# Reordering convolutions, residual sums and stores across three engines in a fused conv kernel

## The chip, the cores and the metric

The kernel runs on one core of a Trainium2 chip. The metric is device time in microseconds (us). Each time is one execution; a kernel's time is the median of its runs.

## The reference, cut to what matters

The input x is (4, 64, 32, 32) in float32: 4 images, 64 channels, 32 by 32 pixels. Four blocks follow one another.

```
# block 0: spatial attention, then two 1x1 convolutions that are added
scores = einsum('bci,bcj->bij', c_, b_); A = softmax(scores, axis=1)
e = x + alpha * einsum('bcj,bkj->bck', d_, A);  y1 = conv1x1(e, wd1) + conv1x1(e, wd2)
# block 1: two 3x3 convolutions with 3-bit weights, batch statistics over all images, residual
out = relu(batchnorm(conv3x3(y1, q(w1))))
y3 = relu(batchnorm(conv3x3(out, q(w2))) + y1)
# block 2: two 3x3 convolutions with 4-bit weights and two taps masked, activations rounded to 4 bits
out = act_quant(bn_eval(conv3x3(y3, wq1)))
x4 = act_quant(bn_eval(conv3x3(out, wq2)) + y3)
# block 3: 1x1 bottleneck, batch statistics, box filters, batch statistics, residual
h = relu(bn_train(einsum('oc,bchw->bohw', w1, x4)))
return relu(x4 + bn_train(box_conv(h)))
```

A batch normalisation needs the statistics of all four images before any image can be normalised. That makes the end of each convolution of block 1 a point where the engines hand over to one another.

## The kernel before, in words

Each image is held as 128 partitions (64 channels times even and odd pixel columns) by 512 elements. `img` holds the four images with borders as two parts: part 0 is the value rounded to TensorE's reduced format and part 1 is what the rounding left. The four 3x3 convolutions are numbered k = 0 to 3 and each accumulates one image b in one PSUM bank, `BANKS[k % 2][b]`. For one image and part there are three main taps (L388, full 128 rows) and side taps (L398 and L401), which use 64 rows each. A side call handles two images together: one in the lower 64 rows and one in the upper, so that the two matmuls of a pair run beside each other. Two side calls with the images swapped finish a pair of images, and only the second call counts `conv_done[k]` up. Side calls have 6 pairs of matmuls for k = 0 and 1, 4 pairs for k = 2 and 2 pairs for k = 3. k = 3 has only part 0.

Every engine works through its own list in the order in which it is written, and semaphores make it wait. There is no planner. The lists in question are these.

- TensorE. For k = 0 the main taps of images 0 and 1 are placed among the last `values` calls of attention; then come the main taps of images 2 and 3 and `all_sides`. k = 1 has the main taps of all four images and then `all_sides`, so that images 0 and 1 are counted done only near the end. `average` (L443) issues 4 filling matmuls, waits for the statistics of VectorE, averages them and issues 9 or 15 more filling matmuls (`keep_busy`, L441). k = 2 and 3 run as pairs of images (`convolve_pair`): pair (0, 1) is finished before pair (2, 3) starts. Then come `bottleneck` (L506, 3 matmuls of an image, result in one bank for all images) and `residuals` (L499, 32 small transposing matmuls a call, two calls per image). The last `bottleneck` counts `h_raw`, 3 filling matmuls follow, and the next average waits for VectorE.
- VectorE. `link_stats(k, b)` (L935) takes the statistics of one image once it is counted done. After conv 1's image 0 come `tanh_weights(3)` and `inner_normalisation` and then the other images. `normalisation` turns the averages into scale and bias. `add_residual(b)` (L954) writes the sum to `tmp`, `low_part(2, b)` (L793) writes part 1 of the image, `round_inner(b)` (L961, L963) rounds the result of conv 2 and writes the image for conv 3, and `outer(b)` (L970 to L973) rounds the result of conv 3 and counts `xi_ready`.
- ScalarE. `outer_out(b)` writes part 0 of image b and then `y3`; `inner(b)` evacuates conv 2 to `tmp`; `scaled(b)` prepares the residual for `outer(b)`. All are recorded under L590. In the kernel before, all four `outer_out` come ahead of the first `inner`, and all four `round_inner` come ahead of the first `outer` on VectorE. `tmp` has one buffer for each image.

Of the kernel before, what the change touches and what calls it, by code (L numbers as in the profile page):

```python
# [25 lines left out]
ACT = mybir.ActivationFunctionType  # L26
AX = mybir.AxisListType

NB, C, H, W = 4, 64, 32, 32
S2 = W // 2  # L30
HW = H * W
HALF = H * S2
JT = HW // 128
# [26 lines left out]
BANKS = ((6, 4, 5, 0), (7, 1, 2, 3))  # L60
# [28 lines left out]
def build(nc, x, wa, wconv, par, cst, out):  # L89
# [6 lines left out]
    act_after = {u: by_act[n] for n, u in enumerate(uses)}  # L96
    slot_of = {u: n % 3 for n, u in enumerate(uses)}

    with ExitStack() as ctx:
        def sb(name, shape, dt=F32):  # L100
            return ctx.enter_context(nc.sbuf_tensor(name, [128] + shape, dt))
# [79 lines left out]
        cols_blk = sb("cols_blk", [C, NB, W])  # L181
        y2 = sb("y2", [NB, HALF])
        y3 = sb("y3", [NB, HALF])
        tmp = sb("tmp", [NB, HALF])
        tmpo = sb("tmpo", [2, HALF])
        x15 = sb("x15", [NB, HALF])
        q_in = sb("q_in", [2, HALF], BF16)
# [87 lines left out]
        def _(pe):  # L275
# [75 lines left out]
            def values(g):  # L351
                b, t = divmod(g, JT)
                y = ps[:, 6 + b % 2, :]
                if g == 0:
                    mm(y, wds[:], xd[:, b, :], start=True, stop=False)
                pe.wait_ge(dz_ready, g + 1)
                for p in range(2):
                    last = mm(y[64 * p:64 * p + 64, :], dz[:, g % 4, :], probs[:, g % 3, 512 * p:512 * p + 512],  # L358
                              start=False, stop=t == JT - 1)
                last.then_inc(pv_done, 1)  # L360
# [23 lines left out]
            def main_taps(k, b, part, begin=True):  # L384

                arrived(k, b, part)
                for kh in range(3):
                    mm(ps[:, BANKS[k % 2][b], :], wq[:, k, kh, :], image(part, b, kh),  # L388
                       start=begin and part == kh == 0, stop=False)

            def side_taps(k, even, odd, begin=False, stop=False):

                n, down = (3, 0) if k < 2 else (2, 1)
                last = (1 if k < 3 else 0, n - 1)
                for part in range(last[0] + 1):
                    for a in range(n):
                        end = stop and (part, a) == last
                        o = mm(ps[:, BANKS[k % 2][odd], :], wq[64:128, k, 3 + a, :],  # L398
                               image(part, odd, a + down, -1, slice(64, 128)),
                               start=begin and part == a == 0, stop=end)  # L400
                        e = mm(ps[:, BANKS[k % 2][even], :], wq[0:64, k, 3 + a, :],  # L401
                               image(part, even, a, 1, slice(0, 64)), start=False, stop=end)
                done = conv_done[k] if stop else sides_done
                o.then_inc(done, 1)
                e.then_inc(done, 1)
# [3 lines left out]
            def swap_images():  # L409

                swaps[0] += 2
                pe.wait_ge(sides_done, swaps[0])

            def convolve(k, b, begin=True):
                main_taps(k, b, 0, begin)
                main_taps(k, b, 1, begin)

            def all_sides(k):
                side_taps(k, 0, 1)
                side_taps(k, 2, 3)  # L420
                swap_images()
                side_taps(k, 1, 0, stop=True)
                swap_images()
                side_taps(k, 3, 2, stop=True)

            def convolve_rest(k):
                side_taps(k, 0, 1)
                convolve(k, 2)
# [9 lines left out]
            def keep_busy(n, bank):  # L438

                for _ in range(n):  # L440
                    mm(ps[:, bank, :], ident_bf[:], spin[:], start=True, stop=True)  # L441
# [13 lines left out]
            pe.wait_ge(id_ready, 1)  # L455
            pe.wait_ge(gen[0], NB - 1)
            main_taps(0, 0, 0)
            main_taps(0, 0, 1)
            values(NB * JT - 2)
            pe.wait_ge(act_step, act_after[("S", NB * JT - 3)])  # L460
            main_taps(0, 1, 0)
            main_taps(0, 1, 1)
            values(NB * JT - 1)
            convolve(0, 2)
            pe.wait_ge(act_step, act_after[("S", NB * JT - 2)])
            convolve(0, 3)
            all_sides(0)
            average(0)
            pe.wait_ge(wq_ready[1], 5)
            for b in range(NB):  # L470
                convolve(1, b)
            all_sides(1)
            average(1)
            def convolve_pair(k, a, b):
                for i in (a, b):
                    main_taps(k, i, 0)
                    if k < 3:
                        main_taps(k, i, 1)
                side_taps(k, a, b)
                swap_images()  # L480
                side_taps(k, b, a, stop=True)

            pe.wait_ge(wq_ready[2], 7)
            convolve_pair(2, 0, 1)
            convolve_pair(2, 2, 3)
            pe.wait_ge(wq_ready[3], 7)
            convolve_pair(3, 0, 1)
            convolve_pair(3, 2, 3)


            pe.wait_ge(wp_ready, 1)
# [11 lines left out]
            def bottleneck(b):  # L503
                pe.wait_ge(xi_ready, b + 1)
                for i in range(3):
                    last = mm(ps[32 * b:32 * b + 32, H_BANK, :], wp[:, i, :], xi[:, b, :], start=i == 0, stop=i == 2)  # L506
                return last

            def residuals(b, h):

                for s in range(8 * h, 8 * h + 8):
                    last = residual(b, s)
                last.then_inc(xt_ready, 1)

            bottleneck(0)
            residuals(0, 0)
            residuals(0, 1)
            bottleneck(1)
            residuals(1, 0)
            bottleneck(2)  # L520
            residuals(1, 1)
            bottleneck(3).then_inc(h_raw, 1)
            keep_busy(3, BANKS[0][3])
            pe.wait_ge(h_mv, 1)
            mm(ps[:, AVG_BANK, 0:2], consts[:, K_AVG8:K_AVG8 + 128], hmv[:], start=True, stop=True).then_inc(h_avg, 1)
            keep_busy(3, BANKS[0][3])
# [59 lines left out]
        def _(act):  # L586
            act.dma_start(wbc[:], wa[:, 0:256 + HEAD]).then_inc(wa_in, 16)

            def run(o, i, f, **kw):
                return nc.scalar.activation(o, i, f, **kw)  # L590
# [17 lines left out]
            def image_out(k, b, src, func, **kw):  # L608

                run(image(0, b), as_rows(src), func, **kw).then_inc(hi_done, 1)  # L610
                run(y_of[k][:, b, :], src, func, **kw).then_inc(gen[k], 1)
# [50 lines left out]
            def inner(b):  # L662

                act.wait_ge(conv_done[2], b + 1)
                act.wait_ge(gen[2], b + 1)
                run(tmp[:, b, :], ps[:, BANKS[0][b], :], ACT.Relu, bias=ev_bias[:, 0:1], scale=ev_scale[:, 0:1])\
                    .then_inc(q_relu, 1)

            def outer_out(b):

                act.wait_ge(sum_ready, b + 1)
                image_out(2, b, tmp[:, b, :], ACT.Relu, bias=bn_b[:, 1:2])

            def scaled(b):

                act.wait_ge(gen[2], b + 1)
                run(x15[:, b, :], y3[:, b, :], ACT.Identity, bias=ev_bias[:, 1:2], scale=LEVELS)\
                    .then_inc(x15_ready, 1)

            for b in range(NB):  # L680
                outer_out(b)
            scaled(0)
            inner(0)
            inner(1)
            scaled(1)
            scaled(2)
            inner(2)
            inner(3)
            scaled(3)


            def x_out(b):
# [38 lines left out]
        def _(dve):  # L731
# [57 lines left out]
            def low_part(k, b):  # L789

                dve.wait_ge(hi_done, NB * k + b + 1)
                dve.wait_ge(gen[k], b + 1)
                V.tensor_tensor(image(1, b), as_rows(y_of[k][:, b, :]), image(0, b).bitcast(F32), ALU.subtract)\  # L793
                    .then_inc(lo_done, 1)
# [156 lines left out]
            normalisation(1)  # L951

            def add_residual(b):
                V.scalar_tensor_tensor(tmp[:, b, :], ps[:, BANKS[1][b], :], bn_a[:, 1:2], y1[:, b, :],  # L954
                                       ALU.mult, ALU.add).then_inc(sum_ready, 1)

            def round_inner(b):
                v = tmp[:, b, :]
                dve.wait_ge(q_relu, b + 1)

                V.tensor_scalar(q_in[:, b % 2, :], v, MAGIC, MAGIC, ALU.add, ALU.subtract).then_inc(q_int, 1)  # L961
                dve.wait_ge(q_int, b + 1)
                V.tensor_scalar(image(0, b), as_rows(q_in[:, b % 2, :]), LEVELS, None, ALU.min).then_inc(q_ready, 1)  # L963
# [10 lines left out]

            add_residual(0)
            add_residual(1)
            add_residual(2)
            low_part(2, 0)
            add_residual(3)
            low_part(2, 1)  # L980
            low_part(2, 2)
            low_part(2, 3)
            for b in range(NB):
                round_inner(b)
            for b in range(NB):
                outer(b)


            dve.wait_ge(h_raw, 1)
# [200 lines left out]
```

## Time and profile before

| What | Value |
|---|---|
| Median of 3 runs | 178.96 us (178.52 to 179.26) |
| The profiled execution's own time | 178.52 us |
| Its span | 176.7 us |
| Mean granted TensorE clock | 0.954 of full speed |
| TensorE busy | 154.5 us, 87% |
| VectorE busy | 109.8 us, 62% |
| ScalarE busy | 88.8 us, 50% |
| Chain that ended last, by engine | PE 64%, DVE 21%, issue 7%, ACT 4% |

PE is TensorE, DVE is VectorE, ACT is ScalarE. The span is what the profiler saw of the program; 1.8 us of the time lie around it. The granted clock is 1.00 at TensorE's upper level (2.4 GHz) and 0.50 at its lower one (1.2 GHz). The chain that ended last is followed back from the last instruction, at each step to what released it, so its parts are on the path that sets the end.

### The profile page before, as it was taken

Reading aid. Unit: us, or ns where it says so; the run is one execution under the profiler, and the core shown is the slowest. Engines: PE = TensorE matmul, PEld = TensorE weight load, DVE = VectorE, ACT = ScalarE, POOL = GpSimd, SP = SyncE. Lnnn points to the kernel's source line nnn. Section 1 sums busy time; section 2 is a strip of 40 time slices with the busy share of each in tenths; the row PEclk is TensorE's granted clock in tenths of the full one; section 3 lists DMA queues with packets and bytes.
Section 4 is the critical chain, followed back from the end, with each engine's and each line's share of the span. In section 5 each row is a group of like instructions: output and inputs, shape, how many; then the busy total and the mean of one; then the engine's idle time right before and its main releaser. Section 6 shows DMA issues by size and latency. Waiting matters only on the chain.

```text
span 176.7 us, 2910 instructions
## 1 busy us (share of the span) xinstructions
PE 154.5 (87%) x1107; PEld 74.7 (42%) x1107; DVE 109.8 (62%) x269; ACT 88.8 (50%) x143; POOL 48.4 (27%) x95
## 2 busy tenths in 40 slices
PE   7988999989989999999999879937999999999500
PEld 1253423242222422223378357803556566689400
DVE  1286568987787889998152736287813395224592
ACT  3336265767476766576260099901925402462063
POOL 6010499999999930000040000000000000000000
PEclk9999999999999999999999999995799999999955
DMA  3593000000000000000000000000000000000014
GB/s 90 132 316 155 4 0 0 2 2 0 0 6 0 0 0 0 4 0 0 0 0 0 2 4 0 0 0 0 0 4 0 0 0 4 4 0 4 0 61 178
DMA packets 1885, 4.28 MB, mean 24 GB/s; under 512 B 208, under 2 KB 592, under 8 KB 1744
## 3 DMA queue, kind: packets, MB, share of 16 engines
q1 hardware_dynamic: 1728, 3.97, 6.7%
q8 instruction: 8, 0.13, 0.3%
q10 hardware_dynamic: 144, 0.13, 0.3%
q14 instruction: 5, 0.04, 0.1%
HBM read 3.06 MB, written 1.05 MB: 23 GB/s over the span
## 4 chain that ended last, share of the span: by engine, by line
PE 64%; DVE 21%; issue 7%; ACT 4%; DMA 2%; DVEq 0%; ACTq 0%
PE ps L388 12%; PE ps L358 11%; PE ps L347 11%; PE ps L398 9%; DVE nmax L872 6%; PE ps L441 4%; DVE st L935 2%; PE ps L550 2%; DMA wbc<-wa 2%; PE ps L499 2%; DVE dz L786 2%; PE ps L321 2%; PE ps L559 2%; PE ps L310 2%; PE ps L401 1%
## 5 line engine op out<-in xcount | busy, mean ns | idle before, releaser
L590 ACT ACTIVATE probs<-ps,nmax 128x1024 f32<-128x1024 f32 x32 | 35.6, 1114 | 28.8 <-DVE nmax L872 28.2
L872 DVE TENSOR_REDUCE nmax<-ps 128x1 f32<-128x1024 f32 x32 | 39.0, 1220 | 9.7 <-PE ps L347 9.4
L358 PE MATMUL ps<-probs,dz 128*64 128x512 f32 x128 | 33.0, 615 | 1.2 <-DVE dz L786 0.9
L347 PE MATMUL ps<-c,b 64*128 64x512 f32 x128 | 32.1, 614 | 1.0 <-ACT probs L590 1.0
L388 PE MATMUL ps<-img,wq 128*128 128x512 f32 x84 | 23.1, 420 | 1.0 <-ACT img L590 0.5
L398 PE MATMUL ps<-img,wq 64*128 64x512 f32 x72 | 20.2, 418 | 0.4
L401 PE MATMUL ps<-img,wq 64*128 64x512 f32 x72 | 20.3, 420 | 0.0
L388 PEld LDWEIGHTS ps<-img,wq 128*128 128x128 f32 x84 | 15.2, 189 | 9.4 <-issue 3.8
L347 PEld LDWEIGHTS ps<-c,b 64*128 64x128 f32 x128 | 10.9, 186 | 19.1 <-ACT probs L590 8.7
L358 PEld LDWEIGHTS ps<-probs,dz 128*64 128x64 f32 x128 | 6.6, 135 | 24.7 <-DVE dz L786 12.4
L398 PEld LDWEIGHTS ps<-img,wq 64*128 64x128 f32 x72 | 12.6, 185 | 6.5 <-issue 2.3
L793 DVE TENSOR_TENSOR img<-y,img 128x512 fp32r<-128x512 f32 x12 | 8.8, 730 | 9.2 <-ACT y L590 9.2
L1071 POOL TENSOR_TENSOR box_t<-parm,consts 128x256 f32<-128x256 f32 x24 | 14.4, 634 | 0.0
L441 PE MATMUL ps<-spin,ident_bf 128*128 128x512 bf16 x43 | 13.3, 454 | 0.0
L401 PEld LDWEIGHTS ps<-img,wq 64*128 64x128 f32 x72 | 12.7, 186 | 0.3
L786 DVE TENSOR_SCALAR dz<-d,rz 128x64 f32<-128x64 f32 x32 | 11.4, 355 | 1.1
L590 ACT ACTIVATE box_t<-ps 128x512 f32<-128x512 f32 x8 | 4.8, 600 | 11.7 <-PE ps L499 7.5
L935 DVE BATCH_NORM_STATS2 st<-ps 128x6 f32<-128x512 f32 x8 | 5.6, 698 | 8.0 <-PE ps L401 7.7
L590 ACT ACTIVATE bn_rstd<-bn_recip 128x1 f32<-128x1 f32 x2 | 0.4, 203 | 17.0 <-DVE bn_recip L913 17.0
L1077 POOL TENSOR_SCALAR box_t<-box_t 128x256 f32<-128x256 f32 x24 | 8.8, 401 | 0.3
L590 ACT ACTIVATE cols_blk<-box_t,consts 128x2048 f32<-128x2048 f32 x4 | 7.7, 2036 | 0.0
L441 PEld LDWEIGHTS ps<-spin,ident_bf 128*128 128x128 bf16 x43 | 4.6, 121 | 6.4 <-issue 4.7
(160 smaller groups left out, 197.8 us busy)
## 6 DMA issues: line engine op xcount, KB each, us to landing
wraw<-wconv SPq DMA_DIRECT2D x1, 1152.0 KB, 9.1
xd<-x SPq DMA_DIRECT2D x4, 256.0 KB, 5.5
out<-box_t SPq DMA_DIRECT2D x4, 256.0 KB, 2.3
consts<-cst SPq DMA_DIRECT2D x1, 322.0 KB, 5.4
wdd<-wa SPq DMA_DIRECT2D x1, 192.0 KB, 2.4
parm<-par SPq DMA_DIRECT2D x1, 163.0 KB, 2.4
wbc<-wa ACTq DMA_DIRECT2D x1, 131.0 KB, 4.1
```

Of the source, the lines that this page charges most:

```text
L347: last = mm(o[:, 512 * p:512 * p + 512], b32[across, b % 2, j], c32[across, b % 2, :], start=True, stop=True)
L358: last = mm(y[64 * p:64 * p + 64, :], dz[:, g % 4, :], probs[:, g % 3, 512 * p:512 * p + 512], start=False, stop=t == JT - 1)
L388: mm(ps[:, BANKS[k % 2][b], :], wq[:, k, kh, :], image(part, b, kh), start=begin and part == kh == 0, stop=False)
L398: o = mm(ps[:, BANKS[k % 2][odd], :], wq[64:128, k, 3 + a, :], image(part, odd, a + down, -1, slice(64, 128)), start=begin and part == a = ...
L401: e = mm(ps[:, BANKS[k % 2][even], :], wq[0:64, k, 3 + a, :], image(part, even, a, 1, slice(0, 64)), start=False, stop=end)
L441: mm(ps[:, bank, :], ident_bf[:], spin[:], start=True, stop=True)
L590: return nc.scalar.activation(o, i, f, **kw)
L786: V.tensor_scalar(dz[:, g % 4, :], d32[:, b % 2, t, :], rz[:, g:g + 1], None, ALU.mult)\
L793: V.tensor_tensor(image(1, b), as_rows(y_of[k][:, b, :]), image(0, b).bitcast(F32), ALU.subtract)\
L872: V.tensor_reduce(nmax[:, i:i + 1], slot(("S", i)), AX.X, ALU.min).then_inc(max_ready, 1)
L935: link(V.bn_stats(st[:, k, b, :], ps[:, BANKS[k][b], :]))
L1071: G.tensor_tensor(edge_buf[i][:, n * W * p:n * W * (p + 1)].rearrange("q (k j) -> q k j", j=W), parm[:, offset + n * p:offset + n * (p + 1 ...
```

## The change

The arithmetic and the number of convolution matmuls stay. The order changes, in four places.

- TensorE, k = 0 to 2: main taps of images 0 and 1, then `convolve_rest`, a function that is already there: side taps (0, 1), main taps of image 2, side taps (1, 0), side taps (2, 3) as the first matmuls of image 3, main taps of image 3, side taps (3, 2). For k = 0 only one part of image 0 stands ahead of each of the last two `values` calls.
- TensorE, k = 3: pair (0, 1) as before; `bottleneck` and `residuals` of images 0 and 1 are woven between the taps of images 2 and 3. `residuals` of image 1 move behind `bottleneck(3)`, where they take the place of 3 filling matmuls; 5 filling matmuls stand ahead of `bottleneck(3)`.
- ScalarE: `tmp` has two buffers instead of four. `scaled(0)` and `inner(0)` move ahead of `outer_out(3)`, and later `inner` calls stand between `scaled` calls. `inner` waits also for `q_ready`.
- VectorE: `add_residual` of images 2 and 3 wait for `gen[2]`. `round_inner(0)` moves ahead of `low_part(2, 3)`, and `outer` calls alternate with `round_inner` calls, beginning with `outer(0)` ahead of `round_inner(2)`.

```diff
-        tmp = sb("tmp", [NB, HALF])
+        tmp = sb("tmp", [2, HALF])
...
             main_taps(0, 0, 0)
+            values(NB * JT - 2)
             main_taps(0, 0, 1)
-            values(NB * JT - 2)
-            pe.wait_ge(act_step, act_after[("S", NB * JT - 3)])
-            main_taps(0, 1, 0)
-            main_taps(0, 1, 1)
             values(NB * JT - 1)
-            convolve(0, 2)
-            pe.wait_ge(act_step, act_after[("S", NB * JT - 2)])
-            convolve(0, 3)
-            all_sides(0)
+            pe.wait_ge(act_step, act_after[("S", NB * JT - 1)])
+            convolve(0, 1)
+            convolve_rest(0)
             average(0)
             pe.wait_ge(wq_ready[1], 5)
-            for b in range(NB):
-                convolve(1, b)
-            all_sides(1)
+            convolve(1, 0)
+            convolve(1, 1)
+            convolve_rest(1)
             average(1)
...
-            convolve_pair(2, 0, 1)
-            convolve_pair(2, 2, 3)
+            convolve(2, 0)
+            convolve(2, 1)
+            convolve_rest(2)
             pe.wait_ge(wq_ready[3], 7)
-            convolve_pair(3, 0, 1)
-            convolve_pair(3, 2, 3)
+            main_taps(3, 0, 0)
+            main_taps(3, 1, 0)
+            side_taps(3, 0, 1)
+            swap_images()
+            side_taps(3, 1, 0, stop=True)
...
             bottleneck(0)
+            main_taps(3, 2, 0)
             residuals(0, 0)
+            main_taps(3, 3, 0)
+            side_taps(3, 2, 3)
             residuals(0, 1)
             bottleneck(1)
+            swap_images()
+            side_taps(3, 3, 2, stop=True)
+            bottleneck(2)
+            keep_busy(5, BANKS[0][3])
+            bottleneck(3).then_inc(h_raw, 1)
             residuals(1, 0)
-            bottleneck(2)
             residuals(1, 1)
-            bottleneck(3).then_inc(h_raw, 1)
-            keep_busy(3, BANKS[0][3])
...
                 act.wait_ge(conv_done[2], b + 1)
-                act.wait_ge(gen[2], b + 1)
-                run(tmp[:, b, :], ps[:, BANKS[0][b], :], ACT.Relu, bias=ev_bias[:, 0:1], scale=ev_scale[:, 0:1])\
+                if b < 2:
+                    act.wait_ge(gen[2], b + 3)
+                else:
+                    act.wait_ge(q_ready, b - 1)
+                run(tmp[:, b % 2, :], ps[:, BANKS[0][b], :], ACT.Relu, bias=ev_bias[:, 0:1], scale=ev_scale[:, 0:1])\
...
-            for b in range(NB):
-                outer_out(b)
+            outer_out(0)
+            outer_out(1)
+            outer_out(2)
             scaled(0)
             inner(0)
-            inner(1)
+            outer_out(3)
             scaled(1)
             scaled(2)
+            inner(1)
+            scaled(3)
             inner(2)
             inner(3)
-            scaled(3)
...
+                if b >= 2:
+                    dve.wait_ge(gen[2], b - 1)
...
             add_residual(0)
             add_residual(1)
+            low_part(2, 0)
             add_residual(2)
-            low_part(2, 0)
+            low_part(2, 1)
             add_residual(3)
-            low_part(2, 1)
             low_part(2, 2)
+            round_inner(0)
             low_part(2, 3)
-            for b in range(NB):
-                round_inner(b)
-            for b in range(NB):
-                outer(b)
+            round_inner(1)
+            outer(0)
+            round_inner(2)
+            outer(1)
+            round_inner(3)
+            outer(2)
+            outer(3)
```

## Rows read from the trace of the kernel before

**Rows 1.** Chain that ended last, attention's end to the bottleneck: start, us, what.

```profile
83.05 1.67 PE ps L388 x6
84.71 1.01 PE ps L358 x4
...
88.39 3.16 PE ps L388 x12
91.55 0.44 PE ps L398
91.99 0.24 PE ps L398
...
120.96 5.90 PE ps L441 x15
126.86 2.93 PE ps L388 x12
...
132.30 3.17 PE ps L388 x12
...
137.97 1.68 PE ps L388 x6
...
141.17 1.68 PE ps L388 x6
...
148.04 0.61 PE ps L506 x3
```

**Rows 2.** Timeline of TensorE around the averages: start, us, instruction, idle before.

```profile
99.73 2.10 PE L441 MATMUL ps<-spin,ident_bf 128*128 128x512 bf16 x9
...
120.37 0.59 PE L448 MATMUL ps<-mv,consts 128*128 128x2 f32 x2 [4.15 <-DVE mv L907]
...
149.65 0.38 PE L525 MATMUL ps<-hmv,consts 128*128 128x2 f32 x2 [0.26 <-DVE hmv L991]
...
150.85 1.23 PE L499 MATMUL ps<-ident_bf,xi 128*32 128x32 bf16 x64
```

**Rows 3.** Timeline of VectorE, same columns.

```profile
83.75 0.25 DVE L786 TENSOR_SCALAR dz<-d,rz 128x64 f32<-128x64 f32 x1
...
114.50 0.49 DVE L850 TENSOR_SCALAR wtmp<-wraw,wden 128x512 f32<-128x512 f32 x1
...
117.86 2.17 DVE L935 BATCH_NORM_STATS2 st<-ps 128x6 f32<-128x512 f32 x3
...
122.52 2.07 DVE L954 SCALAR_TENSOR_TENSOR tmp<-ps,bn_a,y 128x512 f32<-128x512 f32 x3
124.82 0.69 DVE L793 TENSOR_TENSOR img<-y,img 128x512 fp32r<-128x512 f32 x1 [0.23 <-ACT y L590]
125.43 0.74 DVE L954 SCALAR_TENSOR_TENSOR tmp<-ps,bn_a,y 128x512 f32<-128x512 f32 x1
...
133.14 0.43 DVE L961 TENSOR_SCALAR q_in<-tmp 128x512 bf16<-128x512 f32 x1 [3.95 <-ACT tmp L590]
133.60 0.43 DVE L963 TENSOR_SCALAR img<-q_in 128x512 fp32r<-128x512 bf16 x1
...
141.22 0.75 DVE L970 SCALAR_TENSOR_TENSOR tmpo<-ps,ev_scale,x 128x512 f32<-128x512 f32 x1 [0.72 <-PE ps L398]
...
142.47 0.29 DVE L973 TENSOR_SCALAR xi<-xi 128x512 bf16<-128x512 bf16 x1
```

**Rows 4.** Timeline of ScalarE, same columns.

```profile
123.38 0.72 ACT L590 ACTIVATE img<-tmp,bn_b 128x512 fp32r<-128x512 f32 x1 [1.29 <-DVE tmp L954]
...
132.33 1.45 ACT L590 ACTIVATE tmp<-ps,ev_bias,ev_scale 128x512 f32<-128x512 f32 x2 [3.32 <-PE ps L401]
```

**Rows 5.** Windows of TensorE: stretch, length, busy us, granted clock, DMA share, GB/s.

```profile
119.00:119.50 0.50, 0.00 (x0) 0.87 0.00 0
...
126.00:126.50 0.50, 0.50 (x4) 0.80 0.00 0
...
167.00:168.00 1.00, 0.11 (x1) 0.58 0.00 0
```

More of the change, by code:

```diff
@@ L416, in convolve @@
                 main_taps(k, b, 1, begin)
[L418 to L424, printed above, removed]
             def convolve_rest(k):
@@ L457, in _ @@
             main_taps(0, 0, 0)
+            values(NB * JT - 2)
             main_taps(0, 0, 1)
-            values(NB * JT - 2)
-            pe.wait_ge(act_step, act_after[("S", NB * JT - 3)])
-            main_taps(0, 1, 0)
-            main_taps(0, 1, 1)
             values(NB * JT - 1)
-            convolve(0, 2)
-            pe.wait_ge(act_step, act_after[("S", NB * JT - 2)])
-            convolve(0, 3)
-            all_sides(0)
+            pe.wait_ge(act_step, act_after[("S", NB * JT - 1)])
+            convolve(0, 1)
+            convolve_rest(0)
             average(0)
             pe.wait_ge(wq_ready[1], 5)
-            for b in range(NB):
-                convolve(1, b)
-            all_sides(1)
+            convolve(1, 0)
+            convolve(1, 1)
+            convolve_rest(1)
             average(1)
[L474 to L481, printed above, removed]
             pe.wait_ge(wq_ready[2], 7)
-            convolve_pair(2, 0, 1)
-            convolve_pair(2, 2, 3)
+            convolve(2, 0)
+            convolve(2, 1)
+            convolve_rest(2)
             pe.wait_ge(wq_ready[3], 7)
-            convolve_pair(3, 0, 1)
-            convolve_pair(3, 2, 3)
+            main_taps(3, 0, 0)
[3 more added lines that the diff above has]
+            side_taps(3, 1, 0, stop=True)
             pe.wait_ge(wp_ready, 1)
@@ L671, in outer_out @@
                 act.wait_ge(sum_ready, b + 1)
-                image_out(2, b, tmp[:, b, :], ACT.Relu, bias=bn_b[:, 1:2])
+                image_out(2, b, tmp[:, b % 2, :], ACT.Relu, bias=bn_b[:, 1:2])
             def scaled(b):
@@ L953, in add_residual @@
             def add_residual(b):
-                V.scalar_tensor_tensor(tmp[:, b, :], ps[:, BANKS[1][b], :], bn_a[:, 1:2], y1[:, b, :],
+                if b >= 2:
+                    dve.wait_ge(gen[2], b - 1)
+                V.scalar_tensor_tensor(tmp[:, b % 2, :], ps[:, BANKS[1][b], :], bn_a[:, 1:2], y1[:, b, :],
                                        ALU.mult, ALU.add).then_inc(sum_ready, 1)
             def round_inner(b):
-                v = tmp[:, b, :]
+                v = tmp[:, b % 2, :]
                 dve.wait_ge(q_relu, b + 1)
```

## The prediction

> **What bounds the kernel now.** I read the page first: TensorE is busy 87% of the span and holds 64% of the chain that ended last, so an order that leaves it idle costs time at once. Then I read the chain by time from the end of attention to the bottleneck. The convolutions lie on it almost without a gap [rows 1], with one exception. Between convs 1 and 2 TensorE has been idle 4.15 us when the average starts at 120.37 [rows 2], because VectorE still takes three images' statistics from 117.86 [rows 3], behind weight work that began at 114.50. During that idle the granted clock falls to 0.5 and comes back only at about 126.2 (119.0 to 119.5 reads 0.87, 126.0 to 126.5 reads 0.80) [rows 5], so the 15 filling matmuls take 5.90 us [rows 1] where nine took 2.10 us at full clock [rows 2]. Last I read the timelines of VectorE and ScalarE behind that point, since the change reorders exactly those lists. After conv 3 the order is plain: four `outer` on VectorE, then the last bottleneck, which ends at 148.65 (148.04 + 0.61) [rows 1].
>
> I follow the changed order instruction by instruction, with durations of these rows, on the clock of the profiled execution.
>
> **Conv 0: +0.88 us.** A main tap in a run costs 2.93 / 12 = 0.244 us. A run of 12 that follows side taps takes 3.17 us, so this switch costs 0.24 us. The first side pair behind main taps takes 0.44 and the next 0.24, so that switch costs 0.20 us [rows 1]. Six main taps are thus 1.69 us, and a side call of six pairs 1.66 us behind main taps and 1.46 behind another side call. The new order has each switch twice more than before (before: one to the sides; after: three to the sides, two back), 2 x 0.44 = 0.88 us. The values calls move up: main taps from 83.05 (three, with their switch, 0.95 us) reach 84.00, just when `dz` is written (83.75 + 0.25) [rows 1, 3], so this adds no stall. ScalarE gets the last image some 1.4 us sooner, but nobody was waiting for it. Images 0 and 1 are counted done early, which also gives nothing here: two statistics (0.74 us each) remain behind the last matmul, as before. Bounds for the mixed order, which the trace never shows for k below 2: 0 if the switches hide, 4 x 0.51, the cost of the costliest first pair of sides, if each drains; I take the measured 0.20 and 0.24.
>
> **Conv 1: again +0.88 in TensorE, but the statistics come 1.6 us earlier.** Before, TensorE ended at 115.18 (120.37 - 4.15 less four filling matmuls, 1.04). After: 115.18 + 1.76 = 116.94. Images 0 and 1 are counted done 1.46 + 1.69 + 1.66 = 4.81 us ahead of that, at 112.13. VectorE: one statistic (2.17 / 3, with its gap 0.74) to 112.87; the weight work and inner normalisation, 117.86 - 114.50 = 3.36, to 116.23; image 1 to 116.97; images 2 and 3 to 118.45. Before, this point was 117.86 + 2.19 = 120.05. TensorE's idle shrinks from 4.15 to about 0.8 us, the clock stays up, and the average takes 0.38 as at 149.65, not 0.59 [rows 2]. Everything on VectorE behind it moves up by 1.60 + 0.20 = 1.8 us. The filling matmuls take 15 x 0.217 = 3.25 us, to 122.4.
>
> **Conv 2: the 1.8 us (and a warm clock) are partly kept, then a 2.9 us stall.** `add_residual(0)` starts at 122.52 - 1.8 = 120.72. Part 0 of image 0 starts 0.86 later (123.38 - 122.52) at 121.58 and is there at 122.3; its `low_part` starts 1.44 later (124.82 - 123.38) at 123.02 and is there at 123.71 [rows 3, 4]. TensorE starts at 122.4 instead of 126.86, but with a 0.6 us hole before part 1; it has images 0 and 1 through by 125.93, the side taps (4 pairs, 1.17) by 127.10, image 2 by 128.79, side taps (1, 0) by 129.95. `add_residual(2)` now stands behind `low_part(2, 0)` and starts at 123.63 (0.61 behind it, as 124.82 and 125.43 [rows 3]), so image 2 is complete at 126.5, in time.
> Image 3 is not. `outer_out(3)` is queued on ScalarE behind `inner(0)`, and `inner(0)` waits until conv 2 has images 0 and 1 done: 129.95. ScalarE takes 0.67 us for it, part 0 of image 3 starts at 130.67, `low_part(2, 3)` 1.44 later at 132.11 and ends at 132.80. `round_inner(0)` (130.8 to 131.7) stands in front of it but is done by then. TensorE waits from 129.95 to 132.85, 2.9 us, since the side taps (2, 3) ask for both parts of image 3 and everything behind them is queued. Then 0.97 + 1.69 + 1.17 us: conv 2 ends at 136.7 instead of 137.97. Of the gain, 1.3 us are left.
> What this idle does to the clock the trace bounds from both sides. The clock fell about 3.1 us into the idle that began at 116.22, and fell at about 167.2 in a stretch with small matmuls [rows 2, 5]; an idle of 2.9 us doesn't occur in it. Low end: nothing. High end: the 3.83 us of conv 2 left run at half speed, +3.8 us; for comparison the 15 filling matmuls lost 5.90 - 3.25 = 2.65 us. I take nothing, because TensorE is dense on both sides of the idle. The Trainium skill, "TensorE: Matmul & The Clock Gate", section "HAM oscillation — how this bites in real kernels", says that idle gaps between bursts of matmuls return the engine to its half clock, and that work should be ordered without them. That speaks against this order: by it the sum would be larger by up to those 3.8 us; the trace agrees for the gap of 4.15 us.
>
> **Conv 3: 4.7 us longer.** Pair (0, 1) takes 141.17 - 137.97 = 3.20 us [rows 1], to 139.9. Before, pair (2, 3) followed at once; its images were rounded by 140.5 while VectorE had nothing else. Now `round_inner(2)` stands behind `outer(0)`, which waits for 139.9, although its input is there since about 137.4. One `outer` takes 142.47 + 0.29 - 141.22 = 1.54 us until `xi_ready`, 1.46 until the next instruction; one `round_inner` 133.60 + 0.43 - 133.14 = 0.89, and 0.81 until the next [rows 3].
> VectorE: outer(0) 139.93, round 2 141.39 to 142.28, outer(1) 142.20 to 143.74, round 3 143.66 to 144.55.
> TensorE: bottleneck(0) at 141.5 (0.61), main taps of image 2 from 142.3 (0.95) to 143.3, residuals 0.58, a wait for round 3, main taps of image 3 from 144.6 to 145.5, side taps 0.68, residuals 0.58, bottleneck(1) 0.61, side taps 0.75: 148.15. Before, this was 144.37.
> Then outer(2) and outer(3), 1.46 + 1.54: 151.2. bottleneck(2) 149.8 to 150.4, five filling matmuls (1.08) to 151.5, 0.3 us longer than needed, bottleneck(3) 0.61: 152.1. Before 148.65. From the end of conv 2 that is 15.4 instead of 10.7 us.
>
> **Behind it: +0.15.** The 64 small matmuls of image 1, 1.16 us (1.23 with the last one's end) [rows 2], stand in front of the next average, which came 149.65 - 148.65 = 1.00 us behind the bottleneck; it comes 1.16 behind now. ScalarE's `x_out(1)` comes later but ends before VectorE needs ScalarE. The rest of the chain is unchanged. Two buffers of `tmp` cost nothing beyond the waits counted.
>
> **Sum.** 152.1 - 148.65 + 0.15 = +3.6 us. The profiled execution took 178.52 us (span 176.7), which gives 182.1; the median of the runs is 0.44 us higher, which gives 182.6. I say 182.3.
>
> **Rivals.**
> - The clock falls in the 2.9 us stall of conv 2, or among the scattered matmuls of conv 3. For: the clock fell at 167.2 although TensorE had not been idle throughout [rows 5]. Against: 1.95 us of filling matmuls between two gaps around 99 kept it at 1.00. Price 1.4 to 3.8 us, mid 2.3: 184.6 us. Chance 0.18.
> - Not slower: image 3 arrives in time. Place: the side taps (2, 3) of conv 2. If its part 1 is there before 129.95, the 2.9 us go, and the 0.6 us hole with them if the low parts keep pace: 182.1 - 3.5 = 178.6 us, no change; with any better cover in conv 3 it is faster. Against: `outer_out(3)` stands behind `inner(0)` in one in-order list, and `inner(0)` waits for conv 2 itself. It decides from `outer_out(3)` starting before about 127.8. Chance 0.07.
> - The early statistics don't come: VectorE is still held by something else at 112 and conv 1's idle stays as it was, with the fallen clock. Then conv 2's first half starts some 1.8 + 0.88 us later than summed, and the cold filling matmuls cover the 0.6 us hole: 184.3 us. For: the weight work fills that stretch now [rows 3]. Against: it has 4.8 us of cover. Chance 0.05.
> - The conv 3 overlap does better: VectorE's roundings fit between, as they would if `round_inner(2)` and (3) were served ahead of `outer(0)`. Then 1.7 us go: 180.5. Chance 0.07.
>
> **Numbers.** Forecast 0.63, rivals 0.18, 0.07, 0.05, 0.07. The forecast's own range is 181.2 to 183.4; the range for 8 in 10 takes in the conv 3 rival and most of the clock's: 180.6 to 184.8. What a measurement of this kernel can tell from no change is 0.5%, 0.9 us. Slower 0.93; the rest splits over within 0.5% (0.04) and faster (0.03).
>
> **What would show it.** Right: TensorE's wait ahead of the average of conv 1 near 0.8 us with the clock at 1.00; the extra switches inside convs 0 and 1, 0.88 us in each; one wait of nearly 3 us on part 1 of image 3 (L398 waiting for L793); VectorE waiting for conv 3 with L961 behind it; h statistics 3.4 us later. Wrong: ScalarE starting `outer_out(3)` before conv 2's first pair is done; a granted clock at 0.5 inside convs 2 or 3; side and main taps alternating without the 0.2 us.

## The result and the profile after

The changed kernel takes 186.38 us at the median of 6 runs (185.24 to 187.78), the kernel before 178.54 us (177.9 to 179.26) at the median of 6. The ratio is 1.041, interval 1.037 to 1.045: 7.3 us slower. The forecast was slower, 182.3 us, range 180.6 to 184.8: the direction came, but the time lies above the range, and the forecast rise was half of the measured one. Ratios, here and below, leave out the executions that took over 1.5% longer than the fastest of the same kernel; medians take in all.

The page of the changed kernel: busy time by engine, the granted clock in 40 slices of the span (tenths), and the chain that ended last. The profiled execution took 187.32 us (span 185.5), 8.8 us more than the one of before.

```profile
PE 159.8 (86%) x1109; PEld 75.3 (41%) x1109; DVE 109.7 (59%) x269; ACT 88.9 (48%) x143; POOL 48.4 (26%) x95
...
PEclk9999999999999999999999999999759759999955
...
PE 60%; DVE 23%; issue 8%; ACT 5%; DMA 2%; DVEq 0%; ACTq 0%
```

TensorE is 5.3 us busier with two filling matmuls more, and the clock has two dips ahead of the one at the end. The timeline of TensorE after (start, us, instruction, idle before) gives the marks by which all kernels are compared below: the first main taps of conv 0, the average of conv 1 (L440), the first main taps of conv 3 and the average of block 3 (L513).

```profile
82.53 1.00 PE L388 MATMUL ps<-img,wq 128*128 128x512 f32 x3
...
118.38 0.38 PE L440 MATMUL ps<-mv,consts 128*128 128x2 f32 x2 [0.92 <-DVE mv L900]
118.62 3.40 PE L433 MATMUL ps<-spin,ident_bf 128*128 128x512 bf16 x15
...
126.95 1.74 PE L388 MATMUL ps<-img,wq 128*128 128x512 f32 x6
...
132.83 0.76 PE L398 MATMUL ps<-img,wq 64*128 64x512 f32 x1 [2.96 <-DVE img L786]
...
134.83 2.93 PE L388 MATMUL ps<-img,wq 128*128 128x512 f32 x6
...
139.43 1.73 PE L388 MATMUL ps<-img,wq 128*128 128x512 f32 x6
...
144.40 0.81 PE L489 MATMUL ps<-xi,wp 128*32 128x512 bf16 x3 [1.71 <-DVE xi L968]
...
147.36 1.65 PE L388 MATMUL ps<-img,wq 128*128 128x512 f32 x3 [0.44 <-DVE img L958]
...
158.43 0.38 PE L513 MATMUL ps<-hmv,consts 128*128 128x2 f32 x2
```

The wait ahead of L440 is 0.92 us where it was 4.15 [rows 2], and the 15 filling matmuls take 3.40 us. But the side taps (2, 3) of conv 2 wait 2.96 us for part 1 of image 3, six main taps take 2.93 us at 134.83 against 1.74 at 126.95, and three take 1.65 at 147.36 against 1.00 at 82.53. Windows of TensorE after, around these (stretch, length, busy us, granted clock, DMA share, GB/s):

```profile
131.00:132.00 1.00, 0.00 (x0) 1.00 0.00 0
132.00:133.00 1.00, 0.17 (x2) 0.59 0.00 0
133.00:134.00 1.00, 1.00 (x6) 0.50 0.00 0
...
139.00:140.00 1.00, 1.00 (x6) 0.99 0.00 0
...
144.00:145.00 1.00, 0.60 (x3) 1.00 0.00 0
145.00:146.00 1.00, 1.00 (x4) 0.92 0.00 0
146.00:147.00 1.00, 0.91 (x33) 0.50 0.00 0
```

The clock fell at about 132.2 inside the wait for image 3, and at about 145.8, while TensorE was working again after a wait of 1.7 us. The chain that ended last, through the wait for image 3 (start, us, what):

```profile
129.89 0.77 ACT tmp L578
130.66 0.61 ACT img L578
131.28 0.62 ACT y L578
...
131.99 0.70 DVE img L786
...
132.83 0.76 PE ps L398
```

The five rows are `inner(0)`, the two stores of `outer_out(3)`, `low_part(2, 3)` and the first side taps (2, 3): ScalarE's order sets the length of the wait, 2.96 us. From the timeline of VectorE after:

```profile
120.31 1.41 DVE L949 SCALAR_TENSOR_TENSOR tmp<-ps,bn_a,y 128x512 f32<-128x512 f32 x2
...
142.72 0.75 DVE L965 SCALAR_TENSOR_TENSOR tmpo<-ps,ev_scale,x 128x512 f32<-128x512 f32 x1 [8.02 <-PE ps L401]
...
144.17 0.42 DVE L956 TENSOR_SCALAR q_in<-tmp 128x512 bf16<-128x512 f32 x1
```

`add_residual(0)` starts at 120.31. `outer(0)` starts at 142.72, when VectorE has waited 8.02 us for conv 3, and `round_inner(2)` stands behind it, at 144.17.

From conv 0's first main taps to the average of block 3 it is 75.90 us after and 66.68 before (149.65 less 82.97, the latter by the timeline): +9.22. The stretch ahead of it came out 0.44 us shorter in this execution, and the rest of the kernel is as long as before.

### The profile page after: what moved, and what is told of

It reads as the page before. It is cut to its first block, busy times and chain, and to the rows that moved or that the text cites. A ratio compares the mean times of both kernels' runs of the same rounds, so it can differ in the third digit from the quotient of the medians.

```text
span 185.5 us, 2916 instructions
## 1 busy us (share of the span) xinstructions
PE 159.8 (86%) x1109; PEld 75.3 (41%) x1109; DVE 109.7 (59%) x269; ACT 88.9 (48%) x143; POOL 48.4 (26%) x95
## 4 chain that ended last, share of the span: by engine, by line
PE 60%; DVE 23%; issue 8%; ACT 5%; DMA 2%; DVEq 0%; ACTq 0%
PE ps L388 12%; PE ps L398 10%; PE ps L358 10%; PE ps L347 10%; DVE nmax L865 6%; DMA wbc<-wa 2%; PE ps L538 2%; PE ps L401 2%; DVE img L786 2%; DVE dz L779 2%; PE ps L321 2%; PE ps L547 2%; PE ps L482 2%; PE ps L310 2%; DVE st L928 2%
## 5 line engine op out<-in xcount | busy, mean ns | idle before, releaser
L388 PE MATMUL ps<-img,wq 128*128 128x512 f32 x84 | 26.7, 453 | 1.8 <-DVE img L786 0.8
L398 PE MATMUL ps<-img,wq 64*128 64x512 f32 x72 | 23.4, 457 | 3.0 <-DVE img L786 3.0
L401 PE MATMUL ps<-img,wq 64*128 64x512 f32 x72 | 23.4, 457 | 0.0
L388 PEld LDWEIGHTS ps<-img,wq 128*128 128x128 f32 x84 | 15.7, 203 | 12.6 <-issue 6.9
L398 PEld LDWEIGHTS ps<-img,wq 64*128 64x128 f32 x72 | 13.7, 207 | 11.4 <-issue 9.0
L401 PEld LDWEIGHTS ps<-img,wq 64*128 64x128 f32 x72 | 13.7, 207 | 0.5
L965 DVE SCALAR_TENSOR_TENSOR tmpo<-ps,ev_scale,x 128x512 f32<-128x512 f32 x4 | 3.0, 748 | 13.8 <-PE ps L401 8.0
L433 PE MATMUL ps<-spin,ident_bf 128*128 128x512 bf16 x45 | 11.1, 380 | 0.0
```

## The experiments

**Filling the waits of the changed order.** No wait is taken away; filling matmuls hold the clock.

```diff
+                if k == 2:
+                    pe.wait_ge(sum_ready, 4)
+                    keep_busy(12, BANKS[1][3])
                 arrived(k, 3, 0)
...
+            keep_busy(7, BANKS[0][1])
             bottleneck(0)
...
+            keep_busy(3, BANKS[0][1])
             main_taps(3, 3, 0)
...
+            keep_busy(6, BANKS[0][1])
             bottleneck(2)
```

> The changed order, with filling matmuls in TensorE's waits: 12 ahead of the side taps (2, 3) of conv 2, and 7, 3 and 6 ahead of bottleneck(0), the main taps of image 3 and bottleneck(2) in conv 3. No wait of the order is shortened. Theory (the unforeseen part is the fallen clock: about 3.2 us in conv 2 and 2.1 us in conv 3): the granted clock stays at 1.00 from 100 to 172 us and the time is 186.4 - 5.3 = 181 to 182.5 us. Rival (the waits themselves are longer than summed, the clock only follows): 185.5 to 187 us.

Measured: 183.22 us at the median against 177.84 of before, ratio 1.031 (1.027 to 1.036). Against the whole change (1.041) that is a gain although 28 matmuls were added. It lies above the 181 to 182.5 us expected and below the rival's 185.5 to 187. In its trace the clock reads 1.00 through convs 2 and 3. Its timeline of TensorE:

```profile
88.67 1.00 PE L388 MATMUL ps<-img,wq 128*128 128x512 f32 x3
...
138.98 0.47 PE L398 MATMUL ps<-img,wq 64*128 64x512 f32 x1 [0.28 <-DVE img L792]
...
142.99 1.74 PE L388 MATMUL ps<-img,wq 128*128 128x512 f32 x6
...
159.96 0.39 PE L519 MATMUL ps<-hmv,consts 128*128 128x2 f32 x2
```

From first to last it is 71.29 us, 4.6 less than the 75.90 after, and nothing but the filling differs. (What precedes the stretch took 6 us longer in this execution.) The side taps of image 3 start 50.31 us behind the first row, after 50.30 (132.83 - 82.53): the filling neither delays them nor hastens image 3. From them to conv 3 it is 4.01 us, after 6.60 (139.43 - 132.83), so the first fall costs 2.6 us. Conv 3 to the average of block 3 is 16.97 us, after 19.00 (158.43 - 139.43), so the second costs 2.0 us.

> The changed order with only the 12 filling matmuls in the wait of conv 2. Theory: conv 2 ends 3.2 us sooner, 183.2 us if the clock still falls among the scattered matmuls of conv 3, about 181 to 182 us if that fall was bound to the first one. Rival (clock not the cause): 186.4 us, no change.

Measured: 184.83 us, ratio 1.039 (1.032 to 1.045). In its trace the clock is 1.00 through conv 2 and falls in conv 3 just the same, at 145.9, so the second fall does not hang on the first. The interval overlaps that of the whole change; by time alone this run decides nothing.

**One part undone: image 3 stored ahead of inner(0).**

```diff
-        tmp = sb("tmp", [2, HALF])
+        tmp = sb("tmp", [NB, HALF])
...
             outer_out(2)
+            outer_out(3)
             scaled(0)
             inner(0)
-            outer_out(3)
```

> The changed order with one part undone: four buffers of tmp, outer_out(3) ahead of scaled(0) and inner(0) on ScalarE, low_part(2, 3) ahead of round_inner(0) on VectorE. Theory (image 3 comes late because its store is queued behind inner(0)): the 2.9 us wait goes and the clock doesn't fall in conv 2, so 186.4 - 2.9 - 3.2 = 180.3 us; 178.2 us if the fall in conv 3 goes too. Rival (side taps wait for VectorE's add_residual and low_part chain anyway): the wait stays over 1.5 us, over 184 us.

Measured: 181.59 us, ratio 1.019 (1.009 to 1.029): above the theory's 180.3 us and well below the rival's 184. In its trace the clock reads 1.00 through convs 2 and 3, for which the theory had 178.2; conv 0's first main taps to the average of block 3 are 68.11 us (153.85 - 85.74), 1.4 more than before. The wait is gone: in the timeline of TensorE, conv 2's last main taps follow the side taps without one.

```profile
85.74 1.00 PE L388 MATMUL ps<-img,wq 128*128 128x512 f32 x3
...
130.19 1.74 PE L388 MATMUL ps<-img,wq 128*128 128x512 f32 x6
...
134.01 1.75 PE L388 MATMUL ps<-img,wq 128*128 128x512 f32 x6
...
136.87 1.74 PE L388 MATMUL ps<-img,wq 128*128 128x512 f32 x6
```

From the first row to the last it is 51.13 us; after it was 56.90 (139.43 - 82.53) and before 54.93 (137.90 - 82.97). So the wait with its cold matmuls cost 5.8 us, and without them the first half of the change gains 3.8 us. (What precedes the stretch took 3 us longer in this execution.)

**One part undone: all roundings ahead of outer(0).**

```diff
             round_inner(1)
+            round_inner(2)
+            round_inner(3)
             outer(0)
-            round_inner(2)
             outer(1)
-            round_inner(3)
             outer(2)
```

> The changed order with round_inner(2) and round_inner(3) ahead of outer(0) on VectorE; ScalarE and TensorE as changed. Theory: VectorE's queue holds image 2's rounding back behind a wait for conv 3, worth 1.7 us, and the clock's second fall is shorter or gone: ratio to before 1.02 to 1.035 (against 1.04 for the whole change). Rival (TensorE's own list decides): no change, 1.04.

Measured: ratio 1.042 (1.032 to 1.052), no gain. Its windows of TensorE show what can have hidden a gain: behind the fall of conv 2 the clock falls twice more, the last time over the last bottlenecks.

```profile
145.00:146.00 1.00, 1.00 (x30) 0.77 0.00 0
146.00:147.00 1.00, 1.00 (x22) 0.50 0.00 0
...
152.00:153.00 1.00, 0.38 (x1) 0.68 0.00 0
153.00:154.00 1.00, 1.00 (x3) 0.50 0.00 0
```

The last two bottlenecks with the five filling matmuls between them start at 152.62 and 156.05, 3.4 us apart, after at 154.66 and 156.60, 1.9 us: the third fall costs 1.5 us.

So the same edit was run with the waits filled.

> The changed order with the roundings of images 2 and 3 ahead of outer(0) and with filling matmuls in the waits of convs 2 and 3 (12, 7, 3, 6). Theory (moving the roundings saves 1.4 us of TensorE's order, and this was eaten by a third fall of the clock when no filling stood there): the clock holds through convs 2 and 3, ratio 1.031 (filled, roundings late) less 0.7 to 1.4 us: 1.023 to 1.027. Rival (the roundings were never late enough to matter): 1.031.

Measured: ratio 1.032 (1.026 to 1.037), the same as filled with late roundings, as the rival said. The clock reads 1.00 through convs 2 and 3 here. Its timeline of TensorE:

```profile
82.58 1.00 PE L388 MATMUL ps<-img,wq 128*128 128x512 f32 x3
...
136.95 1.74 PE L388 MATMUL ps<-img,wq 128*128 128x512 f32 x6
...
153.74 0.38 PE L519 MATMUL ps<-hmv,consts 128*128 128x2 f32 x2
```

From first to last it is 71.16 us: 4.5 more than before, 4.7 less than after, and only 0.1 less than filled with late roundings (71.29). So half of what the trace lost comes back by holding the clock. What the roundings are worth this pair can hardly show: three filling matmuls stand ahead of the main taps of image 3 in both kernels, where the late rounding had made TensorE wait 0.44 us (147.36 in the timeline after), so they take up the time that an early rounding gives back.

> The changed order with both undone: image 3's store ahead of inner(0) with four buffers of tmp, and all roundings ahead of outer(0). What is left of the change is TensorE's order. Theory: 2.9 + 1.7 us and both falls of the clock go; conv 2 as early as with conv 1's new order alone, less 0.9 us, and the woven bottlenecks of conv 3 still cost some 3 us: 176 to 177.5 us at a before of 177.8, ratio 0.99 to 1.0. Rival (the woven order of TensorE is the cause by itself): 1.03.

Measured: 179.81 us, ratio 1.007 (1.003 to 1.011): a little over the 0.99 to 1.0 of the theory, far from the rival. Its timeline of TensorE gives conv 3 at full clock without filling matmuls in its waits:

```profile
133.44 1.74 PE L388 MATMUL ps<-img,wq 128*128 128x512 f32 x6
...
138.43 0.81 PE L489 MATMUL ps<-xi,wp 128*32 128x512 bf16 x3 [1.73 <-DVE xi L963]
...
149.77 0.38 PE L513 MATMUL ps<-hmv,consts 128*128 128x2 f32 x2
```

That is 16.33 us against 11.75 before (149.65 - 137.90): TensorE's woven order as a whole (the wait of 1.73 us ahead of `bottleneck(0)`, the small matmuls between the taps, the later end) costs 4.6 us, although every rounding is done in time. With the roundings late and the clock at 1.00 too, in the kernel that stores image 3 first, VectorE's timeline has `outer(2)` at

```profile
148.49 0.75 DVE L960 SCALAR_TENSOR_TENSOR tmpo<-ps,ev_scale,x 128x512 f32<-128x512 f32 x1 [3.73 <-PE ps L401]
```

which is 11.62 us behind the first main taps of conv 3 (136.87). With both orders undone it is at

```profile
144.42 0.75 DVE L960 SCALAR_TENSOR_TENSOR tmpo<-ps,ev_scale,x 128x512 f32<-128x512 f32 x1 [4.68 <-PE ps L401]
```

10.98 us behind. The late roundings cost 0.64 us. The ratios of these two kernels, 1.019 and 1.007, lie further apart than that, but their intervals overlap.

**The parts alone, on the kernel before.**

> The kernel before with TensorE's woven order of conv 3 alone; VectorE and ScalarE as before, all roundings early. Theory: conv 3's pair (2, 3) is queued behind bottleneck(0), which waits for VectorE, so the first average of block 3 comes 4.3 to 4.7 us later, more if the clock falls among the scattered matmuls: ratio 1.025 to 1.035. Rival (with the roundings early the weaving hides the bottlenecks): 1.00 or below.

The edit is the change's TensorE order for conv 3, with nothing else touched:

```diff
             convolve_pair(3, 0, 1)
-            convolve_pair(3, 2, 3)
...
             bottleneck(0)
+            main_taps(3, 2, 0)
             residuals(0, 0)
+            main_taps(3, 3, 0)
+            side_taps(3, 2, 3)
...
```

Measured: 184.42 us, ratio 1.038 (1.031 to 1.044). The theory's range ended at 1.035, with the clock named as what could add. Timeline of TensorE, then its window:

```profile
138.19 1.73 PE L388 MATMUL ps<-img,wq 128*128 128x512 f32 x6
...
143.16 1.44 PE L505 MATMUL ps<-xi,wp 128*32 128x512 bf16 x3 [1.71 <-DVE xi L977]
...
155.78 0.38 PE L529 MATMUL ps<-hmv,consts 128*128 128x2 f32 x2
```

```profile
142.00:143.00 1.00, 0.00 (x0) 1.00 0.00 0
143.00:144.00 1.00, 0.84 (x3) 0.50 0.00 0
```

From conv 3's first main taps to the average it is 17.59 us, 5.84 more than before: 4.6 for the order, as in the kernel with both orders undone, and 1.3 for the clock, which fell in a wait of 1.7 us for `outer(0)`. The kernel with both orders undone had the same wait (1.73 us) and kept its clock.

> The kernel before with TensorE's new order for conv 0 alone. Theory: 0.88 us of switches between main and side taps and nothing in return: +0.9 us, ratio 1.005. Rival (the switches hide): 1.000. Rival (the sooner store of image 3 is worth something): below 1.

Measured: ratio 1.0005 (0.996 to 1.005), inconclusive by time. In its trace the stretch from conv 0's first main taps (82.29) to the filling behind conv 0 (97.77) is 15.48 us, before 14.62 (97.59 - 82.97): the 0.86 us of switches are there.

> The kernel before with TensorE's new order for conv 1 alone (side taps between the main taps, images 0 and 1 counted done early). Theory: 0.88 us of switches in TensorE against 2.5 us sooner statistics and a clock that doesn't fall: the first part of conv 2 starts about 5 us sooner, conv 2 ends 4.4 us sooner, ratio 0.975. Rival (early statistics gave nothing): 1.005.

Measured: 174.77 us, ratio 0.979 (0.972 to 0.985). In its trace conv 3 begins 50.51 us (133.70 - 83.19) behind the first main taps, before 54.93: 4.4 us sooner, as worked out. This is the part of the change that pays, and alone it would have been a gain of 3.8 us by the ratio.

> The kernel before with 17 more filling matmuls in the 4.15 us wait behind conv 1. The statistics come as late as before; only the clock is held. Theory (the gain of earlier statistics is two gains, the wait and the clock): filling at full clock ends 2.8 us sooner, but then the image parts set conv 2's start and a hole of 0.6 us opens, so conv 2 ends 1.9 us sooner: ratio 0.989. Rival (all of the 5 us gain is the clock): 0.972. Rival (the clock costs nothing there, image parts are as late): 1.00.

The edit is `keep_busy((4, 21)[k], spare)` for `keep_busy(4, spare)` in `average`. Measured: 176.04 us, ratio 0.991 (0.988 to 0.994), as worked out. Timeline of TensorE:

```profile
119.51 3.40 PE L441 MATMUL ps<-spin,ident_bf 128*128 128x512 bf16 x15
122.93 0.99 PE L388 MATMUL ps<-img,wq 128*128 128x512 f32 x3
124.25 2.48 PE L388 MATMUL ps<-img,wq 128*128 128x512 f32 x9 [0.33 <-DVE img L793]
```

The clock is held, the hole ahead of part 1 opens, and conv 3 begins 1.9 us sooner than before (134.83 - 81.84 = 52.99 against 54.93). More needs the statistics sooner.

> The kernel before with one move on VectorE: the weight work of conv 3 and inner_normalisation go ahead of the statistics of conv 1's image 0, into VectorE's idle stretch of 4 us during conv 1. Theory (the only part of the change that pays is that the statistics of conv 1 come sooner and the clock doesn't fall there): the aggregation starts 3.3 us sooner, TensorE idles about 0.8 us, the filling matmuls run at full clock, conv 2 ends 5.2 us sooner: 173.3 us. Rival (image parts for conv 2 set its start, not the filling matmuls): 3.5 us at most, 175 us. Rival (nothing but the clock counts): 176 us.

```diff
             tanh_weights(2)
-            link_stats(1, 0)
             tanh_weights(3)
             inner_normalisation()
+            link_stats(1, 0)
             link_stats(1, 1)
```

Measured: 172.67 us against 177.84, ratio 0.974 (0.968 to 0.981), faster than both kernels. Timeline of VectorE:

```profile
109.12 0.49 DVE L850 TENSOR_SCALAR wtmp<-wraw,wden 128x512 f32<-128x512 f32 x1
...
113.18 2.90 DVE L935 BATCH_NORM_STATS2 st<-ps 128x6 f32<-128x512 f32 x4 [0.72 <-PE ps L401]
116.11 0.26 DVE L907 BATCH_NORM_AGGREGATE mv<-st 128x2 f32<-128x24 f32 x1
```

The weight work now ends 0.72 us ahead of the first statistic, in a stretch where VectorE was idle, and TensorE's order stays without extra switches. TensorE waits 0.86 us, not 4.15, and conv 3 begins 5.3 us sooner (131.99 - 82.32 = 49.67 against 54.93).

> The kernel before with the weight work ahead of conv 1's statistics (ratio 0.974 by itself) and, as in the change, the last bottleneck ahead of residuals: residuals(1, 1) move behind bottleneck(3). Theory: bottleneck(3) waited about 0.6 us behind these 32 small matmuls, so another 0.5 us goes: ratio 0.970 to 0.972. Rival (the small matmuls now stand in front of the average and cost what they gave): 0.974.

Measured: ratio 0.974 (0.969 to 0.979), no gain over the move by itself that the times can tell. The trace has it all the same. From conv 3's first main taps the last bottleneck ends 10.3 us on (142.59 - 132.25), with the weight work moved alone 10.7 (142.73 - 131.99), and the average of block 3 starts 11.34 us on (143.59) against 11.75 (143.74): 0.4 us sooner, about what the theory said. A gain of 0.4 us is smaller than the intervals of both ratios.

## Why the prediction was wrong, step by step

- **Conv 0, +0.88 us: right.** 0.86 us in the trace of that part alone, with the three main taps meeting `dz` without a stall that shows.
- **Conv 1, 1.8 us sooner on VectorE: right.** From conv 0's start to `add_residual(0)` it is 37.78 us after (120.31 - 82.53) and 39.55 before, -1.77. The wait ahead of the average was forecast at 0.8 and is 0.92 us, the clock held, the filling took 3.40.
- **Conv 2, the wait for image 3: right in cause and size.** Forecast 2.9 us, measured 2.96, and undoing ScalarE's order removed it.
- **Conv 2, "I take nothing" for the clock: the step that failed.** The clock fell in that wait. What follows the wait in conv 2 took 6.60 us where the sum had 3.83; with the clock held it takes 4.01, so the fall is worth 2.6 us. Conv 3 began 3.2 us late against the sum: +1.97 us against before instead of -1.3. My argument, that TensorE is dense on both sides of the idle, does not protect: the clock fell inside the idle, 2.3 us behind the last matmul. The upper bound given, +3.8 us, held. A granted clock of 0.5 inside conv 2 or 3 was one of the signs of being wrong that the prediction named. The Trainium skill, "TensorE: Matmul & The Clock Gate", section "HAM oscillation — how this bites in real kernels", says that idle gaps between bursts of matmuls return the engine to its half clock. The trace agrees at this gap of 2.96 us; at gaps of 1.7 us the traces go both ways.
- **Conv 3, +4.7 us: right in sum at full clock, but the clock's second fall had no term.** At full clock the order takes 16.98 us from its first main taps to the average of block 3 (image 3 stored first: 153.85 - 136.87), where the sum had 16.56. After it took 19.00: 2.0 us are the second fall. A rival priced the late roundings at 1.7 us; they cost 0.64 in the one pair of traces that can show it, which the times can't confirm. Most of the cost stands with the roundings early: the taps of images 2 and 3 stand behind `bottleneck(0)` in TensorE's own list, and that order alone, on the kernel before, gave the ratio 1.038, with 1.3 us from a fall of the clock in it.
- **The rivals.** The one with the fallen clock had 0.18 and priced one fall at 2.3 us. The clock fell twice, 2.6 and 2.0 us in the profiled execution. Conv 2 and conv 3 were named in one rival as alternatives, where they are two separate chances that add.
- **The account.** 3.6 forecast, 4.6 for the two falls, and 1.0 of small terms (0.4 ahead of and in the wait for image 3, 0.2 behind it, 0.4 in conv 3): 9.2 us, which is the +9.22 of the trace, less the 0.44 by which the stretch ahead was shorter: 8.8 us. The profiled execution is 0.9 us longer than the median. At the median the change costs 7.3 us, and filling the waits brings 0.94% or 1.7 us of it back by the ratios, where the traces say 4.6. The filled kernels are 4.9 to 5.4 us slower than before by their medians, where the traces say 4.5 to 4.6. Why the times give back less than the traces was not settled; that some executions of the changed kernel have one fall and not two would fit, but only one execution was traced.

## What to carry to other kernels

An idle stretch on TensorE has two prices, the wait and the half clock of the matmuls behind it, and the second can be as large as the first: 2.6 us beside a wait of 2.96, 2.0 us behind a wait of 1.7. A new wait of 3 us in the middle of dense matmuls should be priced with the fall, and each further wait as a chance of its own. An engine's own list decides what a wait holds up: bottlenecks that wait for another engine, put ahead of taps that are ready, delayed the average of block 3 by 4.6 us, and a store queued behind an instruction that waits for conv 2's first half made a 3 us hole in the second half. Before weaving one engine's work to hide a handover, look for idle time on the engine that is late: moving VectorE's 3.4 us of weight work into its idle stretch gave 2.6%, where the four rearrangements together lost 4.1%.

## What the runs showed of the hardware that was not expected

The granted clock fell from the upper level (2.4 GHz) to the lower (1.2 GHz) 2.3 us behind the last matmul in one case, 1.6 us behind it in another (143.0, last side taps of conv 3 ending at 141.4), and while TensorE was running at 145.8 behind a wait of 1.7 us; in the kernel before it had taken 3.1 us. The same wait, 1.73 us, left the clock alone in two other kernels, the one that stores image 3 first and the one with both orders undone. So a gap of this length costs something in one trace and nothing in the next. The times of one kernel differ too: the changed kernel's 6 runs spread over 2.5 us, and three of its executions, at a mean granted clock of 0.939, took 187.3 to 187.8 us, the one at 0.961 took 185.24. The clock is not all of it: another at 0.958 took 188.73 us, and the kernel with conv 1's wait filled spreads over 1.5 us in 10 runs, all between 0.974 and 0.979.
